# Exponentials of K's features in the order in which their banks are filled, with a split wait before the next batch

**Trace summary.** One profiled execution on the slowest core, in us unless ns is written; L12 is line 12 of the kernel. 1 busy time (PEld: TensorE's weight loads), 2 busy tenths in 40 slices (PEclk: granted clock), 3 DMA queues, 4 the chain that ended last, 5 costly groups with the idle time before them and its releaser, 6 DMA issues.

```text
span 1524.4 us, 29320 instructions; the slowest of 8 cores (1516.5 to 1524.4 us)
## 1 busy us (share of the span) xinstructions
PE 1451.2 (95%) x9117; PEld 671.0 (44%) x9296; DVE 750.4 (49%) x1283; ACT 947.2 (62%) x1721; POOL 63.9 (4%) x82
## 2 busy tenths in 40 slices
PE   4988899999999999889999999999999999999998
PEld 2444454555555555533444444444444444444443
DVE  4265666666666663365444434444443443444432
ACT  5264465656656665667666666666666667666781
POOL 3000000000000000000000000000000000000000
PEclk9999999999999999999999999999999999999999
DMA  9865485555545532422223313323331331333131
GB/s 194 208 172 156 143 200 161 169 162 178 162 152 178 165 133 98 84 77 91 76 97 118 118 56 111 118 71 103 112 122 50 118 118 65 109 111 104 43 111 70
DMA packets 71844, 186.17 MB, mean 122 GB/s; under 512 B 8432, under 2 KB 16624, under 8 KB 69904
## 3 DMA queue, kind: packets, MB, share of 16 engines
q1 hardware_dynamic: 43408, 108.09, 22.2%
q0 software_dynamic: 28288, 76.19, 18.5%
HBM read 142.95 MB, written 50.39 MB: 127 GB/s over the span
## 4 chain that ended last, share of the span: by engine, by line
PE 85%; DMA 5%; DVE 4%; issue 3%; ACT 1%; DVEq 0%; ACTq 0%; SPq 0%; POOLq 0%
PE ps L616 14%; PE ps L621 14%; PE ps L608 13%; PE ps L465 12%; PE ps L472 12%; PE ps L589 7%; PE ps L571 4%; PE ps L411 4%; PE ps L437 3%; DMA xtok<-x_rows 2%; DMA rows_scratch<-rr 1%; DVE stat L666 1%; DMA W<-wk 1%; DMA rb<-rows_scratch 1%; PE ps L524 1%
## 5 line engine op out<-in xcount | busy, mean ns | idle before, releaser
L923 ACT ACTIVATE kp<-ps 128x512 bf16<-128x512 f32 x512 | 269.9, 601 | 145.0 <-PE ps L411 144.9
L858 DVE TENSOR_TENSOR yflat<-ps,rb 64x512 bf16<-64x512 f32 x256 | 175.7, 686 | 265.6 <-ACT rb L1012 263.0
L1007 ACT ACTIVATE rb<-ps 64x512 f32<-64x512 f32 x256 | 151.8, 593 | 215.5 <-PE ps L589 215.0
L997 ACT ACTIVATE kp<-ps 128x512 bf16<-128x512 f32 x512 | 264.9, 605 | 7.3 <-PE ps L571 4.2
L472 PE MATMUL ps<-W,xn 128*128 128x512 bf16 x976 | 248.1, 379 | 14.1 <-DVE yflat L712 5.5
L465 PE MATMUL ps<-xn,W 128*128 128x512 bf16 x979 | 250.7, 386 | 9.4 <-DMA W<-wk 3.4
L621 PE MATMUL ps<-yflat,W 128*128 128x512 bf16 x995 | 258.1, 379 | 1.5 <-issue 0.6
L589 PE MATMUL ps<-kp,xtok 128*128 128x512 bf16 x510 | 193.2, 379 | 2.1 <-DVE yflat L858 0.7
L1012 ACT ACTIVATE rb<-rb 64x512 f32<-64x512 f32 x256 | 161.3, 630 | 39.6 <-ACT rb L1007 3.4
L878 DVE SCALAR_TENSOR_TENSOR ctxacc<-ps,bsum_sb,xb 128x512 f32<-128x512 f32 x128 | 96.1, 750 | 134.6 <-PE ps L621 131.2
L621 PEld LDWEIGHTS ps<-yflat,W 128*128 128x128 bf16 x1024 | 96.4, 98 | 129.6 <-issue 19.9
(11 more groups left out here) (61 smaller groups left out, 1122.6 us busy)
## 6 DMA issues: line engine op xcount, KB each, us to landing
xb<-xT POOLq DMA_DIRECT2D x16, 2048.0 KB, 14.4
outT<-ctxacc SPq DMA_DIRECT2D x128, 256.0 KB, 2.0
xtok<-x_rows SPq DMA_DIRECT2D x14, 2048.0 KB, 12.6
xb<-xT SPq DMA_DIRECT2D x28, 1024.0 KB, 17.6
xn_scratch<-xn POOLq DMA_DIRECT2D x32, 512.0 KB, 5.6
xn<-xn_scratch POOLq DMA_DIRECT2D x8, 1024.0 KB, 9.2
xflat<-xn_scratch POOLq DMA_DIRECT2D x8, 1024.0 KB, 9.1
rb<-rows_scratch SPq DMA_DIRECT2D x14, 512.0 KB, 6.2
```

The lines of the kernel that those rows point to most:

```text
L858: ve.tensor_mul(yT[t % 2][sl, h // 2, :], NUM[H % 2][sl, :], rb[sl, 2 + (H // 2) % 2, :]).then_inc(v_y, 1)
L923: ac.activation(kp[n % 8][:], KF[n % 4][:], AF.Exp).then_inc(a_kp, 1)
L997: ac.activation(kp[m % 8][:], QF[m % 4][:], AF.Exp).then_inc(a_qp, 1)
L1007: ac.activation(rb[o:o + 64, (H // 2) % 2, :], NUM[H % 2][64 - o:128 - o, :], AF.Ln, bias=1e-6).then_inc(a_ln, 1)
```

**Old kernel.**

| | before |
|---|---|
| median of 3 runs | 1526.56 us |
| the profiled execution: its time, its span on the slowest core | 1525.95 us, 1524.4 us |
| TensorE busy (PE) | 1451.2 us (95%) |
| ScalarE busy (ACT) | 947.2 us (62%) |
| VectorE busy (DVE) | 750.4 us (49%) |
| granted TensorE clock, mean of each core | 0.994 to 0.999 |
| feature matmuls L411, idle before them for exponentials L923 | 9.3 us, 9 times |
| exponentials L923, idle before them for features L411 | 144.9 us |

**Reference program.**

```python
xn = layernorm(x)                                   # [8, 8192, 1024]
q, k, v = xn @ Wq + bq, xn @ Wk + bk, xn @ Wv + bv  # 16 heads of 64
q_prime = exp(einsum('bnhd,df->bnhf', q, wq_feat))  # 256 features a head
k_prime = exp(einsum('bnhd,df->bnhf', k, wk_feat))
k_sum   = k_prime.sum(axis=1)
D_inv   = 1.0 / (einsum('bnhf,bhf->bnh', q_prime, k_sum) + 1e-06)
context = einsum('bnhf,bnhd->bhfd', k_prime, v)
attn    = einsum('bnhf,bhfd,bnh->bnhd', q_prime, context, D_inv) @ Wproj + bproj
ffn     = xn @ W.T + b + (xn @ V_r) @ C.T
out     = x + attn + ffn
```

**Change tried.** ScalarE takes the banks in the order 0, 2, 1, 3, in which the feature matmuls complete them, and waits for the n-th completion instead of for the third in two cases. It writes each to the buffer of its bank as before. The feature matmuls no longer wait for all four exponentials of the batch before: their first half (tc 0 and 1, banks 0 and 2) waits for the first two, their second half (tc 2 and 3, banks 1 and 3) for all four. The context groups of the first head wait for three exponentials instead of two, since bank 1 is now third.

```diff
@@ k_features(P), TensorE
                 pe.wait_ge(a_kt, 16 if P < 16 else P + 1)
-                if P >= 1:
-                    pe.wait_ge(a_kp, 4 * P)
                 if P == 0:
 
                     pe.wait_ge(v_xn, xn_count(1, 7))
                     pe.wait_ge(a_xn, 4)
                 for tc in range(4):
+                    if P >= 1 and tc % 2 == 0:
+
+                        pe.wait_ge(a_kp, 4 * P - 2 + tc)
                     for hh in range(2):
                         mm = pe.matmul(KF[2 * hh + tc // 2][:, 256 * (tc % 2):256 * (tc % 2 + 1)],
@@ context(n), TensorE
                 if fc == 0:
-                    pe.wait_ge(a_kp, 4 * P + 2 * hh + 2)
+                    pe.wait_ge(a_kp, 4 * P + 3 + hh)
@@ ScalarE
             def k_exp(n):
 
-                ac.wait_ge(p_kf, 4 * (n // 4) + (1, 3, 3, 4)[n % 4])
+                j = (0, 2, 1, 3)[n % 4]
+                ac.wait_ge(p_kf, n + 1)
                 if n >= 8:
 
-                    ac.wait_ge(p_cx, 4 * (n // 4) - 8 + (2, 2, 4, 4)[n % 4])
-                ac.activation(kp[n % 8][:], KF[n % 4][:], AF.Exp).then_inc(a_kp, 1)
+                    ac.wait_ge(p_cx, 4 * (n // 4) - 8 + (2, 4, 4, 4)[n % 4])
+                ac.activation(kp[4 * (n // 4 % 2) + j][:], KF[j][:], AF.Exp).then_inc(a_kp, 1)
```

**Predicted.** TensorE was taken to set the pace nearly everywhere in the first half, except in the last K tile, a serial loop with ScalarE. Sum: 1526.6 - 4.1 - 0.1 + 0.1 = 1522.5 us, range 1520.6 to 1526.6.

**After the run.** Change in run time: -0.22%.

| | before | after |
|---|---|---|
| median of 10 runs each | 1525.76 us (1524.82 to 1527.47) | 1522.49 us (1521.79 to 1523.85) |
| ratio after to before | | 0.9978, 95% interval 0.9969 to 0.9988 |
| profiled execution: its time, its span | 1525.95 us, 1524.4 us | 1521.79 us, 1520.3 us |
| feature matmuls, idle before them for exponentials | 9.3 us, 9 times | 5.3 us, 6 times |
| exponentials, idle before them for features | 144.9 us | 143.8 us |

The kernel became 3.27 us faster (1525.76 - 1522.49); the interval of the ratio stands for 1.8 to 4.7 us. In the experiments further down, executions in which some cores have a mean granted clock of 0.98 instead of 0.995 took 5 to 7 us longer and are told apart, while the stretches compared there lie behind 600 us, where the clock is 1.00 in the traces of such cores too.

What follows compares the result with a forecast made beforehand.

Steps and rivals of the forecast that it cites:

- In the ordinary tiles nothing changes: Tiles before the last K tile: banks are free long before TensorE returns, so new order and split wait change nothing.
- Seven waits of the last K tile go: Last tile of K's features: seven batches wait for exponentials, 4.7 us in total; shorter rounds there win 4.1 us.
- 2.15 us a round, ScalarE bound by its own 2.07 us: Last K tile: TensorE needs 2.06 us plus some 0.1 us wait; seven rounds fall from 2.74 us, winning 4.1 us.
- Everything behind follows this chain: Behind the last K tile: later work follows the 4.1 us gain, with no transfer seen that would hold it back.
- The early part gives 0.1 us: Two early waits, 4.6 us: only half a batch of features, 0.3 us, can go ahead; 0.1 us gain counted.
- An additional wait may cost 0.05 us a batch: Amid each batch's short matmuls: 120 batches would lose 6 us, ending at about 1528.5 us; 0.1 us counted.
- the likeliest case: Whole kernel: faster by over 0.2%, chance 0.62.

**Why the prediction was right in kind, partly by luck in total, and where its sum was off.**

The main cause of the measured outcome: in the last tile of K's features TensorE and ScalarE waited for each other in turn, 2.74 us a round. A round is one batch of features, 8 matmuls that fill four banks, and the four exponentials that empty them. The change lets TensorE fill two banks again before the fourth exponential is over, and 2.27 us a round are left. With the split wait alone, the exponentials in their old order, the time from that tile's first features to the second half's loop fell from 69.03 to 65.98 us; the whole change gives 65.96 us. With the order alone it was 69.02 us, and with the change everywhere but in that tile 69.00 us. So the split wait in eight batches of 128 carries the gain that can be followed to the end, 3.07 us of the measured 3.27 us (1525.76 to 1522.49 us, ratio 0.9978, 0.9969 to 0.9988). The order in which ScalarE takes the banks adds nothing to it.

Point by point:

- "In the ordinary tiles nothing changes" held. From the sixth tile of K's features to the last, eight batches take 36.69 us on every core before and after, and ScalarE is idle 2.52 us between two batches in both.
- "Seven waits of the last K tile go" held in kind: 4.7 us in seven waits became 1.5 us in four.
- "2.15 us a round, ScalarE bound by its own 2.07 us" is the step that failed. A round took 2.27 us on average, alternately 2.00 and 2.53 us. The prediction gave TensorE 0.1 us for a wait in the middle of its features; in every second round it costs 0.53 us (2.53 - 2.00), of which 0.36 us is the wait and the rest is lost around the break. TensorE then comes to the next features when ScalarE is just finishing, and ScalarE stands 0.47 us until its first bank is full. Seven rounds fell from 19.17 to 15.59 us, 3.58 us of the 4.1 us forecast; at 2.27 us each they would have given 3.3 us, but four of the seven were short ones. When the second half of the features was moved behind other work, the waits went and a round still took 2.21 us, since TensorE loses about 0.21 us at each additional group of these short matmuls, a term that the sum had not.
- "Everything behind follows this chain" failed by 0.50 us: the stretch from Q's first features to the second half's loop grew from 47.12 to 47.62 us. What follows the tile is led by VectorE, whose row of work starts from the last context group and takes 2.07 us, whatever ScalarE does; TensorE's wait for it grew from 0.43 to 0.96 us. That group hangs on the eighth batch, for which the prediction counted nothing. Its features are torn like every second batch's, and from them to VectorE's row takes 2.78 us instead of 2.24 us. 3.58 - 0.54 = 3.04 us is what was left of the seven rounds' gain. With the split wait alone the eighth batch cost 0.25 us, as its features take 0.86 instead of 0.61 us; no run leaves this batch alone whole.
- "The early part gives 0.1 us" is not settled. From the first features to the first context group takes 7.10 us before and 6.77 us after, as means of 8 cores, and 6.80 us with the change everywhere but in the last K tile. On every core the longer of the two early waits for exponentials fell from 3.23 to 2.90 us, by the 0.3 us that half a batch takes. So 0.3 us is won there on the spot. Whether it reaches the end is not shown: the cores reach the last K tile between 557.2 and 565.1 us after their first features before, and between 559.3 and 564.4 us after, a spread that hides it.
- "An additional wait may cost 0.05 us a batch" did not come true where the wait is satisfied: 0.1 us in all was counted, and the 36.69 us of a tile show nothing. Where it is not satisfied, it cost the 0.53 us above.
- The forecast of 1522.5 us met the measured 1522.49 us partly by luck. It subtracted 4.1 us from 1526.6 us; over ten runs the kernel before stood at 1525.76 us, 0.8 us lower, and the gain was 3.27 us, 0.8 us smaller. The two errors cancel. That the gain is over 0.2%, as the likeliest case had it, is not settled: 0.22% was measured, and the interval begins at 0.12%.

**What to carry to other kernels.**

When two engines hand a set of buffers to and fro and each waits for the whole set, look at the stage where the rest of a round is shorter than the hand-over. Let the producer start on the buffers that are already free, and check in the trace which engine is bound afterwards; here removing TensorE's last waits won only 0.14 us of 18.34 us in that stage, because each break of a group of short matmuls has a price of its own. Count the last round apart: what follows the stage may hang on another engine's work, and then the last round wins nothing and pays the price of the change. A new order in which buffers are drained won nothing here, where no drain had waited for a buffer within a batch. Follow the gain to the first point where both traces run alike again.

**What the runs showed of the hardware.**

- A group of 64-row matmuls between 128-row ones costs about 0.21 us for its being there. With the eight feature matmuls in one group a round without waits took 2.00 us, in two groups of four 2.21 us, with the same matmuls in both.
- The granted clock falls to the lower of its two levels (0.50, 1.2 GHz) for some microseconds around the end of the one long standstill near the start. On one core of the kernel before TensorE stood 3.23 us until 74.72 us for exponentials. Its windows (busy times of PE, PEld, DVE, ACT and POOL, then granted clock, share of DMA and GB/s) read:

```profile
70.00:74.00 4.00, 1.50 (x7) 0.49 (x5) 3.20 (x12) 1.43 (x6) 0.00 (x0) 1.00 0.10 39
74.00:76.00 2.00, 1.28 (x10) 0.64 (x11) 0.51 (x1) 1.38 (x4) 0.00 (x0) 0.82 0.07 2
76.00:78.00 2.00, 2.00 (x13) 1.04 (x12) 0.00 (x0) 1.26 (x3) 0.00 (x0) 0.50 0.00 0
```

  The matmuls of 512 columns that follow are slower, two of them in 1.04 us instead of 0.60 us. It happens before and after the change, on most cores. It is not what makes a core the slowest: before the change the one core whose clock stayed at 1.00 there, after the same 3.23 us, took the longest to the last K tile, 565.1 us.
- Once past the early tiles the cores keep one pace to a surprising degree: the 21.91 us of the last K tile repeat within 0.04 us on eight cores and in three kernels, and the 821.64 us from the second half's loop to the end within 0.2 us, while the way to the last K tile differs by 7.9 us between the cores of the profiled execution before. A change of 3 us that the total time shows only with ten runs can be read from a single trace, stretch by stretch.
